# Expert results scattered with an add onto one DRAM row per token that already holds x, in place of two rows per token that are added after loading

**Trace summary.** How to read it: one execution, slowest core, us unless ns; L and a number is a source line. 1 busy time by engine, 2 the same in 40 slices (tenths; PEclk the granted TensorE clock), 3 DMA queues, 4 the chain that set the end, 5 groups by cost and what they waited for, 6 DMA issues and landing times.

```text
span 1825.9 us, 41142 instructions
## 1 busy us (share of the span) xinstructions
PE 1531.1 (84%) x10540; PEld 1163.3 (64%) x10541; DVE 1141.9 (63%) x2354; ACT 956.0 (52%) x1546; POOL 562.4 (31%) x462
## 2 busy tenths in 40 slices
PE   4797467999999999999999985999999999994410
PEld 4676455777777777777777763666666666663310
DVE  7797988677676776767767652333333333335986
ACT  1447448777777777777777741333333333330115
POOL 1657400112111121111211113344444444440671
PEclk9898777999999999999999996999999999998765
DMA  7201354000000000000000005776676567557504
GB/s 252 86 27 43 103 178 136 25 13 12 23 12 23 12 12 23 12 23 12 12 23 12 20 12 158 242 240 202 191 238 208 160 217 236 164 179 263 167 0 141
DMA packets 163469, 187.70 MB, mean 103 GB/s; under 512 B 33364, under 2 KB 131703, under 8 KB 163266
## 3 DMA queue, kind: packets, MB, share of 16 engines
q1 hardware_dynamic: 143666, 149.93, 25.6%
q0 software_dynamic: 18144, 35.99, 6.3%
q10 hardware_dynamic: 1616, 1.28, 0.3%
HBM read 140.89 MB, written 51.34 MB: 105 GB/s over the span
## 4 chain that ended last, share of the span: by engine, by line
PE 66%; DVE 8%; issue 7%; ACT 7%; POOL 3%; DMA 3%; SPq 3%; DVEq 1%; ACTq 0%; POOLq 0%
PE banks L999 27%; PE banks L1107 11%; PE banks L1124 11%; PE banks L987 8%; ACT counts_r L751 4%; PE banks L1116 3%; POOL work L552 2%; POOL work L557 2%; PE banks L1091 2%; DVE big L1603 1%; DVE work L1214 1%; PE banks L1018 1%; DVE big L1634 1%; ACT work L647 1%; DMA big<-ytab 1%
## 5 line engine op out<-in xcount | busy, mean ns | idle before, releaser
L751 ACT CAST counts_r<-banks 128x784 fp32r<-128x784 f32 x392 | 584.4, 1597 | 200.0 <-PE banks L987 195.1
L999 PE MATMUL banks<-parts_r,counts_r 128*128 128x512 f32 x2401 | 617.7, 404 | 25.3 <-ACT counts_r L751 21.4
L999 PEld LDWEIGHTS banks<-parts_r,counts_r 128*128 128x128 f32 x2401 | 435.6, 190 | 128.4 <-issue 45.5
L1214 DVE TENSOR_TENSOR work<-edge,iota_two 128x1024 bf16<-128x1024 bf16 (+1 forms) x784 | 436.7, 624 | 85.0 <-PE banks L987 75.4
L586 POOL DMA_INDIRECT lists<-entry,slot x98 | 116.2, 1185 | 688.4 <-DVEq L1455 638.2
L1124 PEld LDWEIGHTS banks<-big,work 128*128 128x128 f32 x992 | 188.0, 190 | 81.8 <-issue 58.5
L1107 PE MATMUL banks<-work 128*128 x496 | 239.2, 606 | 0.5 <-issue 0.4
L1124 PE MATMUL banks<-big,work 128*128 x992 | 235.3, 380 | 1.0 <-ACT work L818 1.0
L987 PE MATMUL banks<-work 128*128 128x98 bf16 x3136 | 193.6, 210 | 21.7 <-DVE work L1214 9.8
L1557 DVE COPY work<-banks 128x512 f32<-128x512 f32 x124 | 85.8, 692 | 198.6 <-PE banks L1107 197.3
L987 PEld LDWEIGHTS banks<-work 128*128 128x128 bf16 x3136 | 155.8, 99 | 82.0 <-issue 70.5
(11 more groups left out here) (203 smaller groups left out, 1379.5 us busy)
## 6 DMA issues: line engine op xcount, KB each, us to landing
work<-in_L_gnn_w_dram SPq DMA_DIRECT2D x64, 512.0 KB
big<-in_L_gnn_w_dram SPq DMA_DIRECT2D x64, 512.0 KB
ytab<-zeros SPq DMA_DIRECT2D x1, 12416.0 KB
big<-in_L_gnn_b_dram SPq DMA_DIRECT2D x64, 128.0 KB
restab<-big SPq DMA_DIRECT2D x7, 896.0 KB, 4.1
big<-xtab SPq DMA_DIRECT2D x7, 896.0 KB, 11.0
res_mem<-restab SPq DMA_DIRECT2D x24, 256.0 KB, 2.7
xtab<-pair_mem SPq DMA_DIRECT2D x24, 256.0 KB, 2.2
```

What stands on the lines that cost most here:

```text
L751: nc.scalar.copy(counts[h][:, :, i * WB * WN:(i + 1) * WB * WN].rearrange("p b (h w) -> p h w b", h=2), built_ps[i % 2][:, :, 0:WB * WV // ...
L999: last = pe.matmul(agg_ps[h], counts[h][:, b, :], parts[:, b, :], start=(b == 0), stop=(b == NB - 1))
L1214: return dve.tensor_tensor(hot, digits.rearrange("p (c t) -> p c t", t=2).unsqueeze(2).to_broadcast([P, c, n, 2]), iota_two[:, 0:n, :].uns ...
```

**Timings so far.**

| what | value |
|---|---|
| time, median of three runs | 1828.31 us |
| the profiled execution: time, span | 1827.71 us, 1825.9 us |
| granted TensorE clock, mean over the span | 0.93 of full speed |
| scatters to `ytab` (L619) | 124, the first issued at 1131.6 us, the last at 1653.4 us |
| weight loads of the expert stage | 64 of `w1`, 64 of `w2` |
| writing of zeros to `ytab` (L431), on SyncE's queue | 252.7 to 286.0 us |
| column sums for the mean done, mean computed from | 1701.25 us |
| variance ready, root taken from | 1752.37 us |
| moved by DMA, whole span | 187.70 MB |

**Task.**

```python
def _forward(feats, ...):
    m = segment_sum(h[src], dst, num_segments=n) * rsqrt(deg_in)[:, None]
    x = (m @ W_gc + b_gc) + (feats @ W_res + b_res)
    logits = x @ Wg + bg
    vals, idx = jax.lax.top_k(logits, 2)
    gates = softmax(vals)
    # per expert e, for the tokens that chose it (at most CAP = 1024):
    #   h1 = gelu(x_e @ w1[e] + b1[e]);  h2 = h1 @ w2[e] + b2[e]
    core = jnp.zeros((N, D)).at[tok_s].add(g_s[:, None] * y_s)   # two rows a token
    y = x + core
    mean = jnp.mean(y, axis=0)
    var = jnp.mean((y - mean) ** 2, axis=0)
    return (y - mean) * rsqrt(var + 1e-5) * gamma + beta

out = layernorm(feats + _forward(feats, ...), axis=-1)
```

**Modification.**

`ytab` now has one row per token. When a block of `x` is stored to `xtab`, it is stored to `ytab` as well, from the same on-chip buffer, and the writing of zeros is left out but for 128 spare rows. Both results of a token are scattered with `compute_op=ALU.add`, so that the DMA adds them to what the row holds. Two scatters can now meet in one row if they are of different experts. Therefore every scatter waits until the one two tiles in front has landed, and the first tile of an expert waits for the one directly in front as well; within an expert no token stands twice. Padding entries now add into the 128 spare rows, a row of its own for each entry of a tile. The final loads read `ytab` (one row per node) straight into `F`, TensorE sums them as they come, and the additions on VectorE are gone. The kernel's input is loaded into `feats` during the expert stage, where `x` was loaded into `F` before, and GpSimd's addition of `beta` stands directly behind its last scatter.

```diff
-    ytab = nc.dram_tensor("ytab", (2 * N + P, D), F32, kind="Internal").ap()
+    ytab = nc.dram_tensor("ytab", (NPAD + P, D), F32, kind="Internal").ap()
...
-        F = big[:, 0:NB * D].rearrange("p (b d) -> p b d", b=NB)
+        feats = big[:, 0:NB * D].rearrange("p (b d) -> p b d", b=NB)
...
+        F = part(0, NB * D).rearrange("p (b d) -> p b d", b=NB)
...
             sp.wait_ge(consts, 1)
-            n = N * 2 // P
-            sp.dma_start(ytab[0:n * P, :].rearrange("(p r) d -> p r d", p=P),
-                         zeros[:, :].unsqueeze(1).to_broadcast([P, n, D])).then_inc(y_zeroed, 16)
-            sp.dma_start(ytab[n * P:2 * N, :], zeros[0:2 * N - n * P, :]).then_inc(y_zeroed, 16)
+            sp.dma_start(ytab[NPAD:NPAD + P, :], zeros[:, :]).then_inc(pads_zeroed, 16)
...
             def store_x(j, s, nb):
                 sp.wait_ge(x_made, j * 2 + (nb + 2))
-                sp.dma_start(xtab[ds(j * (2 * P), nb * P), :].rearrange("(b p) d -> p b d", p=P), pair_x[s][:, 0:nb, :]).then_inc(x_out[s], 16)
+                for a in (xtab, ytab):
+                    sp.dma_start(a[ds(j * (2 * P), nb * P), :].rearrange("(b p) d -> p b d", p=P), pair_x[s][:, 0:nb, :]).then_inc(x_out[s], 16)
...
                         for j in pieces:
-                            sp.dma_start(F[:, j * BLK7:(j + 1) * BLK7, :], blocks(xtab, j * BLK7, BLK7)).then_inc(x_in, 16)
+                            n = BLK7 if j < NPC - 1 else BLK7 - 1
+                            sp.dma_start(feats[:, j * BLK7:j * BLK7 + n, :], blocks(x, j * BLK7, n)).then_inc(f_in, 16)
+                            if n < BLK7:
+                                sp.dma_start(feats[0:TAIL, NB - 1, :], x[(NB - 1) * P:N, :]).then_inc(f_in, 16)
...
                 sp.wait_ge(y_out[s], sent)
-            pairs = ytab[0:2 * N, :].rearrange("(n k) d -> n (k d)", k=2)
             for g in range(NFG + 1):
                 q, b = group(g)
-                sp.dma_start(results[g][0:q].rearrange("p b k d -> p b (k d)"), group_of(pairs, g)).then_inc(y_in[g], 16)
-            for g in range(NFG + 1):
-                q, b = group(g)
-                if g < NFG:
-                    sp.wait_ge(y_summed, g // 2 + 1)
-                sp.dma_start(feats[0:q, b], group_of(x, g)).then_inc(f_in[g // 3], 16)
+                sp.dma_start(F[0:q, b], group_of(ytab, g)).then_inc(y_in[g], 16)
...
             pool.memset(padlist[:, :, 0], N)
-            pool.memset(padlist[:, :, 1], 2 * N)
-            pool.memset(padlist[:, :, 2:4], 0).then_inc(lists_set, 1)
+            pool.memset(padlist[:, :, 2:4], 0)
+            pool.iota(padlist[:, :, 1], [[1, NSLOT // P]], base=0, channel_multiplier=NSLOT // P).then_inc(pads_numbered, 1)
             pool.iota(tok_i[:, :, :, 0], [[P, NB], [0, 2]], base=0, channel_multiplier=1)
-            pool.iota(tok_i[:, :, :, 1], [[2 * P, NB], [1, 2]], base=0, channel_multiplier=2).then_inc(iotas, 1)
+            pool.iota(tok_i[:, :, :, 1], [[P, NB], [0, 2]], base=0, channel_multiplier=1).then_inc(iotas, 1)
...
                             pool.wait_ge(y_ready, done)
+                            code = pool.value_load(tile_i[0:1, 0, ds(t, 1)], min_val=0, max_val=(8 * NEXP * RING) - 1)
+                            first = pool.snap(((((code >> CJ) + 7) >> 3) + 1) & 1)
+                            landed, sent = pool.to_reg(i * 16 + (16 if s > 0 else 0) + first * 16), pool.to_reg(i * 16 + (32 if s > 1 else 16))
+                            pool.wait_ge(tiles_ready, 1)
+                            pool.wait_ge(y_out[(s - 2) % RING], sent)
+                            pool.wait_ge(y_out[(s - 1) % RING], landed)
                             pool.indirect_dma_start(ytab, bass.IndirectOffsetOnAxis(ap=lt[:, s, 1:2], axis=0), yo[:, s, :], None,
-                                                    bounds_check=2 * N - 1, oob_is_err=False
-                                                    ).then_inc(y_out[s], 16)
+                                                    compute_op=ALU.add).then_inc(y_out[s], 16)
...
+            pool.wait_ge(f_in, 16 * (NPC + 1))
             for g in range(NFG + 1):
                 q, b = group(g)
                 v = feats[0:q, b]
-                pool.wait_ge(f_in[g // 3], 16 * len(range(g // 3 * 3, min(g // 3 * 3 + 3, NFG + 1))))
                 pool.tensor_tensor(v, v, gb_s[0:q, 1, :].unsqueeze(1).to_broadcast(list(v.shape)), ALU.add).then_inc(f_ready, 1)
...
-                    pe.wait_ge(ready, g + 1)
+                    if halves == 1:
+                        pe.wait_ge(y_in[g], 16)
+                    else:
+                        pe.wait_ge(sq_halved, g + 1)
...
             dve.drain().then_inc(consts, 1)
+            dve.wait_ge(pads_numbered, 1)
+            dve.tensor_scalar(padlist[:, :, 1], padlist[:, :, 1], P - 1, NPAD, ALU.bitwise_and, ALU.bitwise_or)
+            dve.drain().then_inc(lists_set, 1)
...
-            dve.wait_ge(x_in, 16 * NPC)
             for g in range(NFG + 1):
-                q, b = group(g)
                 dve.wait_ge(y_in[g], 16)
-                dve.tensor_tensor(F[0:q, b], F[0:q, b], results[g][0:q, :, 0], ALU.add)
-                dve.drain()
-                dve.tensor_tensor(F[0:q, b], F[0:q, b], results[g][0:q, :, 1], ALU.add).then_inc(y_summed, 1)
             dve.wait_ge(sum_done, 1)
```

More of the change, by code:

```diff
@@ L179, in gnn_kernel @@
         b1_s = work[0:NEXP, T5:T5 + H]
[L182 to L187, removed]
+        F = part(0, NB * D).rearrange("p (b d) -> p b d", b=NB)
+        assert T5 + H <= AW + OHW and T5 >= AW and NB * D <= AW + OHW and FB + RING * (HK + 1) * D <= NB * 2 * D
         NWIN = NWT * P
@@ L301, in gnn_kernel @@
         src_in, feats_first, feats_in, weights_in, bases_in, pads_out = sem("src_in"), sem("feats_first"), sem("feats_in"), sem("weights_in"), sem("bases_in"), sem("pads_out")
-        tails_set, lists_set, lists_out, y_zeroed = sem("tails_set"), sem("lists_set"), sem("lists_out"), sem("y_zeroed")
+        tails_set, pads_numbered, lists_set, lists_out, pads_zeroed = sem("tails_set"), sem("pads_numbered"), sem("lists_set"), sem("lists_out"), sem("pads_zeroed")
         iotas, consts, b1_in = sem("iotas"), sem("consts"), sem("b1_in")
@@ L332, in gnn_kernel @@
         x_out = [sem("x_out0"), sem("x_out1")]
-        x_in = sem("x_in")
+        f_in = sem("f_in")
         tables, tables_col, tiles_ready, b1_turned, b1_ready = (
@@ L342, in gnn_kernel @@
             sem("tx_done"), sem("tx_ready"), sem("h_done"), sem("hs_ready"), sem("hT_done"), sem("h1_ready"), sem("tile_done"), sem("y_ready"))
-        y_in, f_in = [sem(f"y_in{g}") for g in range(NFG + 1)], [sem(f"f_in{m}") for m in range(-(-(NFG + 1) // 3))]
-        y_summed, sum_done = sem("y_summed"), sem("sum_done")
+        y_in = [sem(f"y_in{g}") for g in range(NFG + 1)]
+        sum_done = sem("sum_done")
         centred, squared, sq_halved, sq_done = sem("centred"), sem("squared"), sem("sq_halved"), sem("sq_done")
@@ L353, in x_out_total @@
         def x_out_total(parity):
-            return 16 * sum(j % 2 == parity for j in range(NPAIR + 1))
+            return 32 * sum(j % 2 == parity for j in range(NPAIR + 1))
         def res_out_total(m):
@@ L573, in _ @@
                                                 ).then_inc(slow_rows_in, 16)
-            pool.wait_ge(y_zeroed, 32)
+            pool.wait_ge(pads_zeroed, 16)
             for s in range(RING):
-                pool.dma_start(ytab[2 * N + s:2 * N + s + 1, :], zeros[0:1, :]).then_inc(y_out[s], 16)
+                pool.dma_start(ytab[NPAD + s:NPAD + s + 1, :], zeros[0:1, :]).then_inc(y_out[s], 16)
             def send(j, s, nb, valid):
@@ L1159, in _, with over_nodes @@
                     tiles_from(i, 1, None)
-            def over_nodes(ps, ready, a, done, halves=1):
+            def over_nodes(ps, a, done, halves=1):
                 for g in range(NFG + 1):
                     q, b = group(g)
-                    pe.wait_ge(ready, g + 1)
+                    if halves == 1:
+                        pe.wait_ge(y_in[g], 16)
+                    else:
+                        pe.wait_ge(sq_halved, g + 1)
                     for i in range(b.start, b.stop if g == NFG else b.start + BPG // halves):
@@ L1168, in over_nodes @@
                 m.then_inc(done, 1)
-            over_nodes(sum_ps, y_summed, F, sum_done)
-            over_nodes(sq_ps, sq_halved, squares, sq_done, 2)
+            over_nodes(sum_ps, F, sum_done)
+            over_nodes(sq_ps, squares, sq_done, 2)
         @block.vector
@@ L1395, in make_x @@
                 if not isinstance(j, int) or j >= 2:
-                    dve.wait_ge(x_out[s], half * 16)
+                    dve.wait_ge(x_out[s], half * 32)
                 at, rs = pair_x[s][:, h, :], rs_in[:, ds(n, 1)]
```

**Effect.** The kernel now needs 1.6% more time.

The changed kernel took 1857.34 us (median of 8 runs, 1849.68 to 1863.14) against 1828.04 us for the kernel before (10 runs). The ratio is 1.0157, 95% interval 1.014 to 1.0175, so the change makes the kernel slower by about 29 us. The profiled execution took 1860.45 us, with a span of 1858.7 us.

What follows compares the result with a forecast made beforehand. The prediction took TensorE to bound the expert stage, unchanged within 3 us, and the tail to be a pure chain. Sum: 1828.3 - 14 (loads and sums) - 22 (beta additions, centring) = 1792 us, range 1778 to 1812.

Steps and rivals of the forecast that it cites:

- The half about the tail: Tail after the last scatter, a pure chain: all the gain, minus 14 us up to the mean and minus 22 us behind it.
- The half about the expert stage: Expert stage: TensorE is the limit, the new waits sit on idle GpSimd, so it stays as it is within 3 us.
- The last scatter landed 2.12 us after its start, within one tile.: Expert stage: a scatter lands in 2.12 us against about 4.2 us a tile, so the stage stays within 3 us.
- The rings hold eight tiles: Expert stage: rings of eight tiles, beside 230.6 us of GpSimd idle time, keep the stage unchanged within 3 us.
- The way to slower: Expert stage: adding scatters land after 9 us, 64 experts' first tiles wait, stage 576 instead of 522, time about 1846; slower 0.04.
- Loads and sums: Tail up to the mean: load halves to 6.4 MB, additions go, TensorE's sums limit; mean at about 1687, minus 14 us.
- Additions of beta ahead of the centring: Tail: GpSimd's additions start at about 1655 us, end where centring begins; 28 instead of 50.7 us, minus 22 us.
- No gain from the zeros that go: Ahead of the expert stage: the zeros left out ran beside the graph part, so nothing is counted for them.

**Why the prediction was wrong.**

The prediction was faster by 36 us, to 1792 us; measured were 1857.34 us, slower by 29.3 us (ratio 1.0157, 1.014 to 1.0175). The half about the tail held. The half about the expert stage fell: the time from the first to the last scatter was to stay within 3 us of 522 us and grew by 70.6 us.

**The main cause.** The scatters now wait for landings, and an adding scatter lands too late for that. Either part alone is nearly free: adding without waiting cost 7.8 us, waiting with plain scatters 6.7 us. Both together in the kernel before cost 58.3 us (1886.19 against 1827.85 us), and 13.7 us more, give or take some 5, come from adding the padding entries into spare rows instead of dropping them (1857.34 against 1843.61 us with them dropped). Against these 72 us stand 42.6 us won in the tail. In the stage TensorE stood idle for 60.7 instead of 9.8 us and was busy for 19.7 us longer over the same tiles, at a granted clock of 0.97 instead of 0.99.

**"The last scatter landed 2.12 us after its start, within one tile."** This was the failed step; from it the prediction took that waiting for landings costs the stage nothing, "also with the slower adding writes". The row was true, but of a plain scatter at the very end, with no weights being loaded, and of a tile that is nearly all dropped padding: the scatter moved 0.02 MB, where the changed kernel's in the same place moved 0.26 MB (queue, packets, MB, share of 16 engines; the kernel before first):

```profile
q0 software_dynamic: 48, 0.02, 3.3%
q0 software_dynamic: 288, 0.26, 61.2%
```

With gathers four tiles ahead, where the trace has every landing, plain scatters took 2.1 to 6.6 us (median 2.5) and adding ones 3.6 to 7.5 us (median 3.9). In the changed kernel itself they took 3.7 to 9.3 us (median 4.7, of 78), and the chain that ended last shows them one behind the other (start us, us, what):

```profile
1362.13 8.07 DMA ytab<-work,lt
1371.06 3.81 DMA ytab<-work,lt
1382.16 7.74 DMA ytab<-work,lt
```

With some 0.8 us until the next one starts, even the quickest link of 3.8 us comes to 4.6 us, over the 4.2 us in which TensorE delivers a tile. The gap is small when the landing is quick, and large when it is slow: 52 scatters that a landing released came on average 5.7 us after the one in front, which makes 78 us more than at 4.2 us each. With every scatter made to wait for the one in front, the stage grew from 592 to 725 us, 5.9 us a tile, and the kernel took 1990.58 us; 86.0% of the chain between 1200 and 1700 us were landings. That dose shows that the link is what costs.

**"The rings hold eight tiles", so a late scatter is absorbed.** This failed as well. Results have eight places, but GpSimd issues scatters and gathers in one order, and the gather for six tiles ahead stands behind the scatter that waits. GpSimd can start scatters 3.2 us apart; had the 71 intervals that no landing ended been that short, nearly all of the loss would have been caught up (52 x 5.75 + 71 x 3.2 = 526 us), but they took 4.1 us. How little room there is was shown by gathers four tiles ahead: 2037.24 us in the kernel before, although it has no wait for a landing, and 2137.23 us in the changed one. With that shorter lead the change lengthened the stage by 134 us instead of 70.6. On the other side, issuing the gather ahead of the waiting scatter gave 1946.4 us, since GpSimd then waited 93.9 us for lists whose place a landing frees. In the changed kernel TensorE's new idle time is all ahead of the transposes of gathered tokens (35.5 us put down to no engine and 20.4 us to the gather's landing, against 3.9 and 2.8 before). So the delays reach TensorE by way of the gathers. What remains open is how much of the 70.6 us is the order of gather behind scatter and how much the sum of the links; no run separated the two.

**The way to slower was named, with too high a bar.** The rival took landings of 9 us, one link for each of the 64 experts and nothing else, and got a stage of 576 us. An expert with two tiles pays at least 3.2 us for the second tile and then a link of 4.6 us or more, against 8.4 us for two tiles of TensorE, so that a landing over some 4.4 us already hurts (an estimate: 8.4 - 3.2 - 0.8); and the padding rows were not counted at all. That 576 us lies near the measured 592 is luck, as it was 52 intervals of 5.7 us and 71 of 4.1 us. A chance of 0.04 for slower was far too small for a step whose landing time under load no row had shown.

**Loads and sums: -14 us expected, -13.6 us measured.** Half the bytes, no additions on VectorE, and TensorE's sums as the limit: 23.73 us of unbroken sums after a first landing of 5.89 us. This step was right; the sums were the limit as was said.

**Additions of beta ahead of the centring: -22 us expected, -26.6 us measured.** The mechanism was right: the additions were over at 1759.1 us, the centring began at 1761.4 us, and VectorE's pass took 2.28 instead of 6.60 us. The size was a little low: 3.34 us a group instead of the estimated 3.5, and last sums of 2.4 us instead of some 5 (24.5 us in all against 28). The additions took 27.5 us instead of some 33, as the estimate came from a row in which they ran beside VectorE.

**No gain from the zeros that go** was right: the first scatter started at 1134.2 instead of 1131.6 us, although the DMA share between 200 and 300 us fell from 0.49 to 0.11.

The Trainium skill, in "DMA: Bandwidth & Descriptors", section "Rules for kernel authors", states that an accumulating DMA reads its destination and writes it later, that another write that lands in between is lost, and that one has to wait for the earlier DMA's semaphore. That is why the waits can't be left out where two experts meet in one row; no run here tried it. The Trainium skill, in "DMA: Bandwidth & Descriptors", section "Anatomy of one DMA — SWDGE (gpsimd) path", puts most of a DMA's fixed cost of about 2 us into the confirmation of the last write rather than into setting it up. The total agrees for a plain scatter on idle queues, with 2.12 us from start to landing (the adding one in the same place took 3.72 us). The split is not borne out: the issue alone occupied GpSimd for 1.02 of the 2.12 us.

**What to carry to other kernels.**

Before a wait for a DMA's landing is put on an in-order queue, price the whole link (issue, landing of that kind of DMA under the stage's own traffic, restart) against the interval at which the busiest engine delivers; a landing read at the quiet end of a trace is too short, and shorter still if the transfer read there is a small one. Adding in DRAM saves a pass at the end but turns independent writes into a chain, so test the adding and the waiting apart and together: here 7.8 and 6.7 us alone made 58.3 us together. Look also at what else stands in the queue behind the wait, above all gathers for later tiles, and at how many tiles of lead they really have.

**What the runs showed of the hardware beyond the expected.**

- An adding scatter of 128 rows of 1 KB occupied GpSimd for 1.58 us, a plain one for 1.02 us, in every kernel alike.
- The landing of the last scatter, a tile of which most entries are padding, came 2.99 to 3.10 us after its start with adding, 3.72 us with the padding rows added as well, and 2.12 us for the plain one. Over all 124 tiles with gathers four tiles ahead, the median was 3.9 us for adding scatters and 2.5 us for plain ones.
- With every scatter waiting, most intervals fell into two clusters, near 4.7 and near 7.0 us. The landings on the chain alternate in the same way:

```profile
1302.51 3.87 DMA ytab<-work,lt
1307.22 6.17 DMA ytab<-work,lt
1314.23 3.72 DMA ytab<-work,lt
```

- The slow landings go with loads of an expert's weights that SyncE issues just behind the scatter. In the timeline of that kernel such loads stand behind the scatter at 1307.22 us, and none behind those at 1302.51 and 1314.23 us:

```profile
1307.69 0.40 SPq L486 DMA_DIRECT2D work<-in_L_gnn_w_dram  x1
1308.29 0.40 SPq L488 DMA_DIRECT2D big<-in_L_gnn_w_dram  x1
```

Counted over its 124 scatters, the 58 with a weight load issued within 2.5 us behind them landed after 5.7 to 6.5 us (mean 6.2), the other 66 with a median of 3.8 us. Plain scatters show the same in the kernel before with gathers four tiles ahead: 4.9 us on average for 20 with such a load behind them, a median of 2.5 us for the other 104.

- The DMA engines were not busy all the time: their mean share in the stage was 0.78 with adding alone, where little was lost, and 0.73 in the changed kernel (both 1200 to 1600 us).
